# First work of two following layers placed inside the last groups of the 8-expert layers, and a normalisation in two slots

**Trace summary.** How to read it: one execution, slowest core, us unless ns; L and a number is a source line. 1 busy time by engine, 2 the same in 40 slices (tenths; PEclk the granted TensorE clock), 3 DMA queues, 4 the chain that set the end, 5 groups by cost and what they waited for, 6 DMA issues and landing times.

```text
span 1355.7 us, 27551 instructions
## 1 busy us (share of the span) xinstructions
PE 1152.2 (85%) x9496; PEld 685.6 (51%) x9496; DVE 1021.1 (75%) x2476; ACT 710.8 (52%) x1248; POOL 678.7 (50%) x825
## 2 busy tenths in 40 slices
PE   1169985888988888749995889999999999999998
PEld 1157763555655555437773335444554445545443
DVE  6755655787877878355555988888988988888885
ACT  3233442554666665323333556757667576666665
POOL 5750331653433333551151985656665566565664
PEclk9999995898999999559997999999999999999999
DMA  8232320000000000024121633423433334434354
GB/s 252 93 110 64 89 70 1 24 10 2 2 1 1 2 2 1 20 76 116 33 57 43 143 117 106 120 103 108 119 118 111 109 110 121 109 114 114 131 137 107
DMA packets 90753, 107.35 MB, mean 79 GB/s; under 512 B 13806, under 2 KB 54512, under 8 KB 89980
## 3 DMA queue, kind: packets, MB, share of 16 engines
q1 hardware_dynamic: 85944, 93.51, 23.7%
q0 software_dynamic: 4096, 8.40, 2.3%
q10 hardware_dynamic: 580, 3.68, 0.9%
HBM read 88.76 MB, written 16.78 MB: 78 GB/s over the span
## 4 chain that ended last, share of the span: by engine, by line
PE 55%; DVE 24%; issue 9%; ACT 6%; POOL 5%; SPq 0%; DMA 0%; POOLq 0%; DVEq 0%; ACTq 0%
PE PS L1129 5%; PE PS L1131 5%; PE PS L1130 5%; PE PS L639 3%; PE PS L627 3%; DVE R L1268 2%; PE PS L1152 2%; PE PS L1154 2%; PE PS L1153 2%; PE PS L623 2%; DVE R L1666 2%; PE PS L1459 2%; PE PS L629 2%; PE PS L641 2%; DVE PS L1256 2%
## 5 line engine op out<-in xcount | busy, mean ns | idle before, releaser
L1209 POOL TENSOR_TENSOR R<-R 128x512 f16<-128x512 f32 x256 | 297.0, 1161 | 209.1 <-ACT R L1194 208.6
L1194 ACT ACTIVATE R<-R 128x512 f16<-128x512 f32 x256 | 160.6, 627 | 152.5 <-DVE R L1268 151.6
L1256 DVE SCALAR_TENSOR_TENSOR PS<-PS,R 128x512 f32<-128x512 f32 x256 | 177.1, 692 | 69.9 <-PE PS L1131 47.7
L1268 DVE TENSOR_TENSOR R<-PS,R 128x512 f32<-128x512 f32 x256 | 174.3, 681 | 8.1 <-POOL R L1209 5.0
L1188 ACT ACTIVATE R<-PS 128x512 f32<-128x512 f32 x256 | 150.5, 588 | 54.8 <-PE PS L1131 53.2
L1570 ACT ACTIVATE R<-PS 128x768 f32<-128x768 f32 x128 | 103.4, 808 | 51.1 <-PE PS L1429 49.3
L694 ACT ACTIVATE R<-PS 128x512 f32<-128x512 f32 x96 | 57.3, 597 | 134.1 <-PE PS L629 120.6
L538 POOL DMA_INDIRECT R<-sorted_y,pos x64 | 63.3, 989 | 126.4 <-DMA sorted_y<-R 112.1
L1819 POOL TENSOR_TENSOR carrier<-minus_half 128x1 f32<-128x1 f32 x128 | 26.8, 209 | 192.2 <-ACT R L1570 191.7
L1129 PE MATMUL PS<-XH,wu_hi 128*128 128x512 f16 x256 | 97.7, 382 | 21.4 <-DVE R L1268 21.1
L735 DVE CAST R<-R 128x512 f16<-128x512 f32 x96 | 43.4, 452 | 95.5 <-PE PS L641 88.5
(11 more groups left out here) (308 smaller groups left out, 3191.7 us busy)
## 6 DMA issues: line engine op xcount, KB each, us to landing
R<-routed SPq DMA_DIRECT2D x512, 128.0 KB, 3.0
R<-sorted_x SPq DMA_DIRECT2D x12, 512.0 KB, 5.5
sorted_y<-R SPq DMA_DIRECT2D x24, 256.0 KB, 2.3
R<-in_w SPq DMA_DIRECT2D x2, 2048.0 KB, 8.2
sorted_x<-zeros SPq DMA_DIRECT2D x12, 256.0 KB, 4.8
X<-in_x SPq DMA_DIRECT2D x4, 512.0 KB, 5.0
out<-X SPq DMA_DIRECT2D x8, 256.0 KB, 3.1
sorted_x<-R,pos POOLq DMA_INDIRECT x64, 2.2
```

Of the source, the lines that this page charges most:

```text
L1194: act.activation(h_hi[:, (u - 1) % H_BUF, :], t2[:, (u - 1) % 2, :], ACT.Copy).then_inc(S("f1_hi"), 1)
L1209: g.tensor_tensor(h_lo[:, u % H_BUF, :], t2[:, u % 2, :], h_hi[:, u % H_BUF, :], ALU.subtract).then_inc(S("f1_lo"), 1)
L1256: v.scalar_tensor_tensor(PS[:, 2 + b, :], PS[:, 2 + b, :], INV_A, gate[:, u % G_BUF, :], ALU.mult, ALU.mult)\
L1268: v.tensor_tensor(t2[:, b, :], PS[:, 2 + b, :], w_rows[:, u % W_BUF, :], ALU.mult).then_inc(S("f1_t2"), 1)
```

**Old kernel.**

| What | Before |
|---|---|
| time, median of 3 | 1356.67 us |
| the profiled execution, its time and its span | 1357.48 us, 1355.7 us |
| TensorE busy | 1152.2 us (85%) |
| VectorE busy | 1021.1 us (75%) |
| ScalarE busy | 710.8 us (52%) |
| GpSimd busy | 678.7 us (50%) |
| stretch 200 to 210 us: TensorE busy, granted clock | 0.81 us, 0.71 |
| stretch 210 to 225 us: TensorE busy, granted clock | 9.09 us, 0.50 |
| stretch 730 to 736 us: TensorE busy, granted clock | 0.00 us, 0.50 |

**Task.**

```python
def _L0_ffn_ref(x, wr, br, w1, b1, w2, b2):          # 8 experts, one per token
    expert_id = jnp.argmax(jnp.einsum('bsh,he->bse', x, wr) + br, axis=-1)
    h = jax.nn.gelu(jnp.einsum('bsh,ehf->ebsf', x, w1) + b1[:, None, None, :], approximate=False)
    y = jnp.einsum('ebsf,efh->ebsh', h, w2) + b2[:, None, None, :]
    return jnp.einsum('ebsh,bse->bsh', y, jax.nn.one_hot(expert_id, 8))
# _L0_attn_ref: causal softmax attention, 16 heads of 8, sequences of 256
# _L1_attn_ref: linear attention with a decay; _L1_ffn_ref: softmax over 40, top 6, 32 real experts of width 64
x = L0_attn_x                                         # 16 x 256 x 128
x = x + 0.5 * _L0_ffn_ref(_layernorm(x), ...)
x = x + _L0_attn_ref(_layernorm(x), ...)
x = x + 0.5 * _L0_ffn_ref(_layernorm(x), ...)
x = x + 0.5 * _L1_ffn_ref(_layernorm(x), ...)
x = x + _L1_attn_ref(_layernorm(x), ...)
x = x + 0.5 * _L1_ffn_ref(_layernorm(x), ...)
```

**Modification.** In the first 8-expert layer, hooks behind each of the last groups' steps (side_pe, side_act, side_dve) run the statistics of tokens 0 to 1023, the normalisation, transposes and the four projections of sequence 0. The projections there alternate between PSUM banks 1 and 0; the second quarter's statistics follow. In the second 8-expert layer the hooks run the routing chain of pass 0 and the start of pass 1's, in PSUM bank 0 and, for the weight table, bank 6; the 32-expert layer's unit loop then starts at unit -3 in place of -27. For that the routing tiles move to the front of the shared SBUF region. GpSimd adds the first quarter's results among the gathers. In attention, ScalarE's normalisation of half A goes from slot 5 of the step before the window to slots 0 and 1 of the window's own step, and GpSimd scatters 5 tiles inside the last step instead of 8, and the rest, with the subtractions of two chunks, behind it. Lines of dots stand, among others, for parts that only carry this through (PSUM bank by misc(p, o), removal of the old first parts).

```diff
@@ -182,17 +182,17 @@
 
         take = region()
         take([TILES, ROW], F16)
-        gate = take([G_BUF, CW])
-        t2 = take([2, CW])
-        h_hi = take([4, CW], F16)
-        h_lo = take([4, CW], F16)
-        yT = take([CW])
-        w_rows = take([W_BUF, CW])
         lg, ra, rb, s3 = (take([CHUNK_T, E1T]) for _ in range(4))
         top8 = take([CHUNK_T, 8])
         wsplit = take([CHUNK_T, 2 * E1R], F16)
         r4 = take([4, CHUNK_T])
         wT = take([2, CW])
+        w_rows = take([W_BUF, CW])
+        gate = take([G_BUF, CW])
+        yT = take([CW])
+        t2 = take([2, CW])
+        h_hi = take([4, CW], F16)
+        h_lo = take([4, CW], F16)
         x_mul, x_add = (sb(n, [P, TILES]) for n in ("x_mul", "x_add"))
 
 
-                for k in range(HALF_T // 2, HALF_T):
+                for k in range(5, HALF_T):
                     f0_scatter(g, n, k)
-                ln_pool(g, s, PARTS - 1)
+                    if k == 10:
+                        p1_low_rows(g, n, HALF_C)
+                        p1_low_rows(g, n, HALF_C + 1)
+                        ln_pool(g, s, PARTS - 1)
...
             for k in range(HALF_T):
                 f0_gather(g, n, k)
-            for quarter in range(2):
-                for piece in range(PART_T // 2):
-                    f0_add(g, n, quarter, piece)
+                if k >= HALF_T - PART_T // 2:
+                    f0_add(g, n, 0, k - (HALF_T - PART_T // 2))
+            for piece in range(PART_T // 2):
+                f0_add(g, n, 1, piece)
             if s + 1 < len(stages):
                 ln_pool(g, s + 1, 0)
                 ln_pool(g, s + 1, 1)
+            else:
+                pre_rstd_pool(g, 0)
+                pre_rstd_pool(g, 1)
...
                     down(g, p, k, e[k])
+                    side_pe(pe, n, g, k)
...
-        PREPARE_FROM, WINDOW_FROM, PIECES = 6, 7, BATCH // 2
-        WINDOW_AT, PREPARE_AT = 3, 5
+        WINDOW_FROM, WINDOW_AT, PIECES = 7, 3, BATCH // 2
+        SCATTERS_INSIDE = 5
...
                 if h in (0, 4):
-                    pe.wait_ge(S("at_qk"), b * 4 + (2 if h == 0 else 4))
+                    pe.wait_ge(S("at_qk"), b * 4 + (2 if h == 0 and b else 4))
...
+            def prepare(i, part):
+                tiles = (2 * i, 2 * i + 1)
+                if part == 0:
+                    act.wait_ge(S("ea_nmr"), i // (PIECES // 2) + 1)
+                    if i > 1:
+
+                        act.wait_ge(S("ea_lo"), i - 1)
+                    for k in tiles:
+                        act.activation(xn[:, 1, k % 4, :], X[:, k, :], ACT.Identity, bias=nmr[:, k:k + 1], scale=rstd[:, k:k + 1])
+                else:
+                    for k in tiles:
+                        ins = act.activation(rows[:, k, 0:P], X[:, k, :], ACT.Identity, bias=nmr[:, k:k + 1], scale=rstd[:, k:k + 1])
+                    ins.then_inc(S("ea_xn"), 1)
...
-                    i = prepared(b, h)
-                    if i is not None:
-                        prepare(i)
+                    if h in (0, 1) and window(b, WINDOW_AT) is not None:
+                        prepare(window(b, WINDOW_AT), h)
...
@@ -1829,18 +1821,16 @@
                     f0_gather(g, 0, HALF_T + b * HALF + h)
                 elif b == 2:
                     f0_add(g, 0, 2 + h // 4, h % 4)
-                elif prepared(b + 1, h - 1) is not None:
-                    i = prepared(b + 1, h - 1)
+                elif h == 2 and window(b + 1, WINDOW_AT) is not None:
+                    i = window(b + 1, WINDOW_AT)
                     g.wait_ge(S("ea_xn"), i + 1)
                     g.tensor_tensor(rows[:, 2 * i:2 * i + 2, P:2 * P], xn[:, 1, 2 * (i % 2):2 * (i % 2) + 2, :], rows[:, 2 * i:2 * i + 2, 0:P],
                                     ALU.subtract).then_inc(S("ea_lo"), 1)
-                elif b == BATCH - 1:
+                elif b == BATCH - 1 and h < SCATTERS_INSIDE:
                     if h == 0:
                         g.wait_ge(S("f0_pos"), 3)
                         g.wait_ge(S("ea_lo"), PIECES)
                     f0_scatter(g, 1, h)
-                    if h in (4, 6):
-                        p1_low_rows(g, 1, HALF_C + (h - 4) // 2)
 
             for b in range(BATCH):
...
+        def start_bank(j):
+
+            return 1 - j % 2
+
+        def start_turn(pe):
+            pe.wait_ge(S("at_xn"), 1)
+            for k in range(BATCH_T):
+                ins = pe.transpose(PS[:, 0, k * P:(k + 1) * P], xn[:, 0, k, :], ident[:, :])
+            ins.then_inc(S("at_xT"), 1)
+
+        def start_project(pe, j):
+            if j == 0:
+                split_ready(pe, "wqk", "bqk2")
+                loaded(pe, "ones16")
+                pe.wait_ge(S("at_xl"), 1)
+            elif j > 1:
+                pe.wait_ge(S("at_qk"), j - 1)
+            for i in range(2):
+                ps = PS[:, start_bank(j), i * SEQ:(i + 1) * SEQ]
+                w = slice((2 * QK_ORDER[j] + i) * P, (2 * QK_ORDER[j] + i + 1) * P)
+                pe.matmul(ps, hi["wqk"][:, w], xh, start=True, stop=False)
+                pe.matmul(ps, hi["wqk"][:, w], xl, start=False, stop=False)
+                pe.matmul(ps, lo["wqk"][:, w], xh, start=False, stop=False)
+                ins = pe.matmul(ps, rows2["bqk2"][:, w], const16["ones16"][:, :], start=False, stop=True)
+            ins.then_inc(S("at_qk_ps"), 1)
+
+        def start_high(act):
+            act.wait_ge(S("at_xT"), 1)
+            act.activation(xh, PS[:, 0, 0:SEQ], ACT.Copy).then_inc(S("at_xh"), 1)
+
+        def start_qk_high(act, j):
+            act.wait_ge(S("at_qk_ps"), j + 1)
+            act.activation(qk_hi[:, j, :], PS[:, start_bank(j), :], ACT.Copy).then_inc(S("at_qkh"), 1)
+
+        def start_norm(v, b):
+            normalise(v, xn[:, 0], b * BATCH_T, BATCH_T).then_inc(S("at_xn"), 1)
+
+        def start_low(v):
+            v.wait_ge(S("at_xh"), 1)
+            v.tensor_tensor(xl, PS[:, 0, 0:SEQ], xh, ALU.subtract).then_inc(S("at_xl"), 1)
+
+        def start_qk(v, j):
+            v.wait_ge(S("at_qkh"), j + 1)
+            q = QK_ORDER[j]
+            v.scalar_tensor_tensor(QKr[:, 0, 2 * q:2 * q + 2, :], qk_hi[:, j, :].rearrange("p (u q) -> p u q", u=2),
+                                   plain["neg_qlo" if q < 2 else "neg_klo"][:, :],
+                                   PS[:, start_bank(j), :].rearrange("p (u q) -> p u q", u=2), ALU.mult, ALU.add).then_inc(S("at_qk"), 1)
+
+        def side_pe(pe, n, g, k):
+            if n == 0:
+                if (g, k) == (10, 0):
+                    start_turn(pe)
+                elif (g, k) == (10, 3):
+                    start_project(pe, 0)
+                elif g == 11 and k < 3:
+                    start_project(pe, k + 1)
+            elif (g, k) == (10, 1):
+                pre_pe(pe, 0, -3)
+            elif (g, k) == (11, 0):
+                pre_pe(pe, 0, -1)
+            elif (g, k) == (11, 3):
+                pe.wait_ge(S("f0_y"), 4 * GROUPS_T - 1)
+                pre_pe(pe, 0, 10)
+
+        def side_act(act, n, g, k):
+            if n == 0:
+                if (g, k) == (10, 1):
+                    start_high(act)
+                elif g == 11:
+                    start_qk_high(act, k)
+            elif (g, k) == (10, 0):
+                pre_act(act, 0, -4)
+                pre_act(act, 0, -3)
+            elif (g, k) == (10, 3):
+                pre_act(act, 0, -1)
+            elif (g, k) == (11, 1):
+                pre_act(act, 0, 3)
+            elif (g, k) == (11, 2):
+                pre_act(act, 1, -4)
+
+        def side_dve(v, n, g, k):
+            if n == 0:
+                if (g, k) == (8, 3):
+                    f0_stats_dve(v, 0, 0, 0)
+                elif (g, k) == (9, 3):
+                    ln_ready(v, 1, 0)
+                    start_norm(v, 0)
+                elif (g, k) == (10, 2):
+                    start_low(v)
+                elif g == 11:
+                    loaded(v, "neg_qlo", "neg_klo", "bo0")
+                    for j in range(4):
+                        start_qk(v, j)
+                        if j == 0:
+                            start_norm(v, 1)
+                    f0_stats_dve(v, 0, 0, 1)
+            elif (g, k) == (8, 2):
+                pre_dve_b(v, 0, -11)
+            elif (g, k) == (8, 3):
+                pre_dve_b(v, 0, -10)
+                pre_dve_b(v, 0, -9)
+            elif (g, k) == (9, 0):
+                pre_dve_a(v, 0, -8)
+                pre_dve_b(v, 0, -8)
+                pre_dve_a(v, 0, -7)
+            elif (g, k) == (9, 1):
+                pre_dve_b(v, 1, -11)
+                pre_dve_b(v, 1, -10)
+            elif (g, k) == (9, 2):
+                pre_dve_b(v, 1, -9)
+                pre_dve_a(v, 1, -8)
+                pre_dve_b(v, 1, -8)
+            elif (g, k) == (9, 3):
+                pre_dve_a(v, 1, -7)
+                pre_dve_a(v, 0, -5)
+            elif (g, k) == (10, 0):
+                pre_dve_a(v, 1, -5)
```

(56 more changed lines are left out.)

**Forecast.** Around both layer boundaries, waits through short dependent operations on VectorE, ScalarE and GpSimd were taken as the bound, TensorE mostly idle. Terms 15 + 7 + 1 + 1 = 24 us off 1356.7 gave 1333 us, 8 in 10 between 1325 and 1344.

**Effect.** Run time went down by 1.6%.

The kernel after took 1333.35 us (median of 3 runs, 1332.19 to 1337.43) against 1356.67 us (1356.15 to 1357.3). The ratio is 0.9835, 95% interval 0.9802 to 0.9868. Its profiled execution took 1333.35 us with a span of 1331.6 us.

The account below looks back on a forecast made before the run.

Parts of the forecast that it names:

- First boundary, 15 us: Between first 8-expert layer and attention: projections move between the last matmuls, so score maxima start near 211, not 226.5; 15 us.
- The same boundary, its wait: At the first 8-expert layer's end: VectorE's weight split holds until 200.1; three of four combinations queue behind, about 4.5 us.
- Second boundary, 7 us: Routing of the first pass: logits inside the last group, about 722.5, bring the 32-expert layer's first unit 7 us earlier.
- The expert layer behind it is bound by TensorE, so this stays.: In the 32-expert layer: TensorE bounds it, so the 7 us won at the second boundary stay.
- Between attention and the second 8-expert layer, 1 us: GpSimd's scatters and subtractions leave the last selects: about 2 us, of which one may be taken back.
- the loading of half A: Between attention and the second 8-expert layer: its later loading may take back one of about 2 us.
- The normalisation, 1 us: In attention: splitting four operations of 0.48 us gives at most a few tenths in each of eight steps, 1 us.
- strongest way to the other side: Inserted waits hold TensorE in last groups, eight attention steps stall 3 us each, clock low longer: 1362 us; slower 0.03.

**Why the prediction was right, and which of its terms were not.**

The forecast was 1333 us, measured were 1333.35. The reason it gave is the main cause: at both layer boundaries short dependent operations stood in the open while TensorE was nearly idle, and the change put them beside the last groups' matmuls. Of the 24.1 us between the two traces 13.2 were won by attention's first division and 9.3 at the start of the 32-expert layer. Run apart, the first boundary alone took 0.9914 of the time before (1344.09 us), and all other parts without it 0.9928 (1345.21 us); together they give 0.9843, and the whole change 0.9835. But several terms were off, and that they cancelled was luck.

- *First boundary, 15 us.* The new time held: the forecast had the first maximum of the scores near 211, and it came at 211.76, with the weight split done at 202.0 (200.1 was forecast), the combinations 4.8 us behind it (4.5), the statistics 2.5 (3) and the decay setup 2.4 (3.3). The old time was misread: the forecast took 226.5 for the first maximum, but 226.56 is the second, and the first started at 224.38. First against first the gain is 12.6 us, and 13.2 at the first division, as the stretch between them took 38.85 us in place of 39.43. The decay exponentials on ScalarE, done at 213.4, now stand ahead of the first value eviction, but from the first maximum to the next step's first combination it is 6.13 us, and was 6.15, so they cost nothing there.
- *The same boundary, its wait.* That the weight split holds the projections was right: with the split one group earlier the last group took 6.45 us in place of 8.85 (4.89 before), and the kernel took 1330.42 us. The layer as a whole ended 5.9 us later than before in the kernel after: 4.0 in that last group, 2.4 of them this split, and 2.1 in group 9, where VectorE waited 3.49 us for GpSimd's additions. GpSimd began its gathers at 154.94 there and between 151.6 and 152.0 in the five variants that have this boundary moved; none of them shows the delay in group 9, so it isn't a steady cost.
- *Second boundary, 7 us.* This was too small: 9.3. The logits were placed at 722.5 on the old time scale; the trace has 702.63, which with the layer's 17.5 us lead is 720.1, 2.4 us earlier; the work inserted in that layer cost it only 0.5 us (a lead of 18.0 at its first eviction, 17.5 at its last). What follows was 1.2 us shorter, and 1.3 were forecast.
- *"The expert layer behind it is bound by TensorE, so this stays."* This step failed in the kernel's own trace, where 2.7 of the 9.3 us were lost in the next passes. VectorE's product of two SBUF tiles took 4.78 us, in place of 1.64, beside an unbroken run of GpSimd's additions and subtractions, and TensorE waited 3.6 us for VectorE there. But GpSimd ran the same operations without a gap at the same place in the kernel before. With the second boundary moved and attention's normalisation put back, the product took 1.64 us beside them and nothing was lost; with the additions spread out it took 0.91 us and 0.3 us were lost. The four traces with 4.78 to 4.80 us lost 2.7 each. So the loss is VectorE's wait for GpSimd; why it is long in some traces stays open.
- *Between attention and the second 8-expert layer, 1 us.* The sum was right (21.7 - 17.0 = 4.6 won, 3.7 lost, 0.9 left), the reason for the part taken back was wrong. It wasn't the loading of half A: VectorE's bias addition (0.42 to 2.00 us) and comparison (0.29 to 2.40 us) were held by GpSimd's subtractions. With two of these moved ahead of the scatters the bias addition took 0.42 us again and the comparison, whose subtraction stayed, 2.39.
- *The normalisation, 1 us.* Each window step became 0.26 us shorter, 2.1 us in all, so the term was too small by half; but in the kernel after two of the steps lost 1.1 us each to a fall of the granted clock, and the three other traces that have both this part and the first boundary lost 2.2 us in the same way. With the normalisation put back none of these steps lost any, and the kernel took 1332.6 us, no different from 1333.35.
- What was not foreseen: 2.2 us more of lead by sequence 4 and 1.7 us in the divisions of sequences 13 and 14. Both go with the granted clock of the traces. From sequence 1 to 2 the kernel after took 21.31 us at a mean clock of 0.97, and four of its variants 24.5 us at 0.78; in those the first boundary's lead of 12.9 to 14.8 us shrank by 1.1 until sequence 4. For sequences 13 and 14 it is the kernel before that has the lower clock (0.92 and 0.73, against 1.00 and 0.80 in the kernel after), and all seven later traces agree with each other. With one trace of the kernel before it stays open whether that is its code or this execution.

Of the strongest way to the other side, waits in the last groups did hold TensorE, at the price given above. A stall of eight window steps by 3 us each didn't appear: GpSimd's subtraction in slot 2 was early enough for the transposes in slot 3.

The Trainium skill, page "SBUF — State Buffer", section "Summary: rules for kernel authors", says that a VectorE instruction with two SBUF inputs and a GpSimd instruction that reads SBUF exclude each other, and that the second to issue is fully blocked until the first is finished. The traces agree on the blocking (0.42 against 2.00 us, without and with the subtractions beside it). They differ on its length: the product issued at 765.30 wasn't done until 770.08, past six ends of GpSimd instructions, and in the kernel before the same product was done 1.64 us after its issue, past two; the bias addition sat through both subtractions of 558.40 to 560.66. Beside the issue of an indirect DMA by GpSimd the bias addition took 0.42 us.

**What to carry to other kernels.**

At a layer boundary, list the dependent chain that runs while the main engine idles and move it beside the last groups' work, but first clear the long side jobs out of those groups: one weight split there held the last group for 2.4 us. Then go through the GpSimd work that shifts with the change: two pairs of subtractions that came to lie beside two-input operations of a serial VectorE chain cost 3.7 us. A sum that comes out right isn't proof of its terms; marks common to both traces show each of them, if the same occurrence of an instruction is taken in both. And one trace of each kernel isn't enough for terms of a few us: the same operation took 1.64 or 4.8 us beside the same work of GpSimd, and the granted clock moved single steps of about 20 us by 1.1 to 3.3 us.

**What the runs showed of the hardware.**

- VectorE's operations on two SBUF tiles can wait out a train of GpSimd's elementwise operations and not just the one that runs. One product took 0.31 us alone (median), 0.91 us with one addition between the subtractions, and with two 1.64 us in three traces and 4.78 to 4.80 us in four, though the train lay at the same place beside the product in all seven, to some 0.03 us.
- The granted clock fell to 1.2 GHz for some microseconds within steady attention steps in some traces and not in others: a step of 20.1 us took 21.2 at a mean clock of 0.92 and 22.3 at 0.85. Windows read 0.50, 1.00 or a mix. The Trainium skill, page "TensorE: Matmul & The Clock Gate", Part 1, names 1.2 and 2.4 GHz as the two states one sees, which the trace bears out.
